# Expert output rows scattered to their tokens' choices during the expert stage, through a slot table, in place of gathers at the end

## The edit

The output rows go to `choice_rows`, which has one row for each token and choice, in the order of tile, choice and token. A table in DRAM, `slot_choices`, gives for each of the 8192 slots the row of `choice_rows` that it belongs to. It is first filled with each slot's own spare row (an empty slot's output goes there), and then, behind the 64 dispatch scatters, 64 further indirect DMAs of 128 elements of 4 bytes write the choices in. The sync engine reads it back into SBUF. After each half expert GpSimd scatters 128 rows of output by it; the sync engine's stores are gone. At the end the sync engine loads `choice_rows` in 16 plain loads of 1 MB into 4 buffers. `choice_rows` is cleared beforehand (16 MB), since dropped choices are never written. VectorE no longer computes the gather's row numbers.

```diff
-NGR = 12
+NGR = 4
...
-    expert_out = nc.dram_tensor("expert_rows", [SLOTS, D], F32, kind="Internal").ap()
+    choice_out = nc.dram_tensor("choice_rows", [NT * P * TOPK + SLOTS, D], F32, kind="Internal").ap()
+    slot_choice = nc.dram_tensor("slot_choices", [SLOTS + NT * P * TOPK, 1], U32, kind="Internal").ap()
...
                 for b in range(BATCH):
                     wait(sp, c_proj, 2 * b)
                     sp.dma_start(ctT, ctxT[b].rearrange("(k p) n -> p k n", p=P)).then_inc(ctxT_in, 16)
+                    if b == 0:
+                        sp.wait_ge(choices_ready, 1)
+                        sp.dma_start(slot_choice[0:SLOTS, :].rearrange("(c p) a -> p (c a)", p=P), slot_at,
+                                     allow_slow_non_contiguous=True).then_inc(slots_empty, 16)
+                        sp.wait_ge(zeroed, 1)
+                    for n in ((0,), (1,), (2, 3), ())[b]:
+                        clear_choices(n)
                     yield
...
             load_gate_up(0, 0)
             load_rows(0, 0)
             load_rows(1, 1)
             load_down(0, 0)
+            sp.wait_ge(slots_filled, 16 * NT * TOPK)
+            sp.dma_start(slot_at, slot_choice[0:SLOTS, :].rearrange("(c p) a -> p (c a)", p=P),
+                         allow_slow_non_contiguous=True).then_inc(slots_in, 16)
             sp.wait_ge(s_added, TPB * EARLY + TPB)
             sp.wait_ge(pairs_kept, 48)
             load_gate_up(1, 1)
             load_down(1, 1)
...
                 expert_dma(2 * i + 1, 1, False)
-                store_expert(2 * i, 0)
                 expert_dma(2 * i + 2, 0, False)
-                store_expert(2 * i + 1, 1)
...
+            def load_choices(T):
+                sp.dma_start(grow[T % NGR], choice_out[TOPK * P * T:TOPK * P * (T + 1), :].rearrange("(k p) c -> p k c", p=P)
+                             ).then_inc(back_in[T % NGR], 16)
...
+            for s in range(2):
+                sp.wait_ge(y_out[s], 16 * E)
+            for T in range(NGR):
+                load_choices(T)
+            for T in range(NT):
+                if T + NGR < NT:
+                    sp.wait_ge(combined, TOPK * (T + 1))
+                    load_choices(T + NGR)
+                store_rows(T)
...
                     pool.indirect_dma_start(
                         out=dispatched, out_offset=bass.IndirectOffsetOnAxis(ap=scatter_at[:, c:c + 1], axis=0),
                         in_=XR[:, T, :], in_offset=None).then_inc(scattered, 16)
-            pool.wait_ge(y_out[0], 16 * (E // 2) + 16)
-            pool.wait_ge(y_out[1], 16 * (E // 2) + 16)
-            for T in range(NT):
-                for k in range(TOPK):
-                    c = T * TOPK + k
-                    if c >= NGR:
-                        pool.wait_ge(combined, c - NGR + 1)
+            pool.wait_ge(slots_empty, 16)
+            for c in range(NT * TOPK):
+                pool.indirect_dma_start(
+                    out=slot_choice, out_offset=bass.IndirectOffsetOnAxis(ap=scatter_at[:, c:c + 1], axis=0),
+                    in_=own_choice[:, c:c + 1], in_offset=None).then_inc(slots_filled, 16)
+            pool.wait_ge(slots_in, 16)
+            for e in range(E):
+                for t in range(2):
+                    pool.wait_ge(e_y, 2 * e + t + 3)
                     pool.indirect_dma_start(
-                        out=grow[c % NGR], out_offset=None, in_=expert_out,
-                        in_offset=bass.IndirectOffsetOnAxis(ap=gather_at[:, c:c + 1], axis=0)).then_inc(gathered[c % NGR], 16)
+                        out=choice_out, out_offset=bass.IndirectOffsetOnAxis(ap=slot_at[:, 2 * e + t:2 * e + t + 1], axis=0),
+                        in_=ey[e % 2][:, t, :], in_offset=None).then_inc(y_out[e % 2], 16)
...
             def output(e, s, i):
-                wait(dve, y_out[s], 16 * i + 16)
+                wait(dve, y_out[s], 32 * i)
...
             def combine(c):
                 T = c // TOPK
-                dve.wait_ge(gathered[c % NGR], 16 * (c // NGR + 1))
-                dve.scalar_tensor_tensor(xtile(T), grow[c % NGR], choice_w[:, c:c + 1], xtile(T),
+                dve.wait_ge(back_in[T % NGR], 16 * (T // NGR + 1))
+                dve.scalar_tensor_tensor(xtile(T), grow[T % NGR][:, c % TOPK, :], choice_w[:, c:c + 1], xtile(T),
                                          ALU.mult, ALU.add).then_inc(combined, 1)
```

More of the change, by code:

```diff
@@ L119, in flamingo_block @@
         arena = sb("arena", [P, 27072], F32)
-        small = sb("small", [P, 720], F32)
-        small_u = sb("small_u", [P, 2 * NT * TOPK], U32)
+        small = sb("small", [P, 680], F32)
+        small_u = sb("small_u", [P, 3 * NT * TOPK], U32)
         def part(at, n):
@@ L137, in scal @@
             cursor[0] += n
-            assert cursor[0] <= 720
+            assert cursor[0] <= 680
             return small[:, cursor[0] - n:cursor[0]]
@@ L280, in flamingo_block @@
         y_out = [sem(f"y_out{s}") for s in range(2)]
-        gathered = [sem(f"gathered{s}") for s in range(NGR)]
+        back_in = [sem(f"back_in{s}") for s in range(NGR)]
+        choices_ready = sem("choices_ready")
+        slots_empty = sem("slots_empty")
+        slots_filled = sem("slots_filled")
+        slots_in = sem("slots_in")
         combined = sem("combined")
@@ L347, in flamingo_block @@
         scatter_at = small_u[:, 0:NT * TOPK]
-        gather_at = small_u[:, NT * TOPK:2 * NT * TOPK]
+        own_choice = small_u[:, NT * TOPK:2 * NT * TOPK]
+        slot_at = small_u[:, 2 * NT * TOPK:3 * NT * TOPK]
         def mean_of(s):
@@ L427, in flamingo_block @@
         ey = [part(17408 + 1024 * s, 1024).rearrange("p (c h) -> p c h", c=2) for s in range(2)]
-        grow = [rows_mem[:, 512 * s:512 * (s + 1)] for s in range(NGR)]
+        grow = [rows_mem[:, TOPK * D * s:TOPK * D * (s + 1)].rearrange("p (k c) -> p k c", k=TOPK) for s in range(NGR)]
         hS2 = part(5632, FSC * SEQ).bitcast(F16).rearrange("p (a j t) -> p a j t", a=2, j=FSC)
@@ L482, in clear_rows, with clear_choices @@
                              zero.bitcast(F16).unsqueeze(1).to_broadcast([P, rows // P, 2 * D])).then_inc(rows_cleared, 16)
+            def clear_choices(n):
+                rows = NT * P * TOPK // BATCH
+                sp.dma_start(choice_out[n * rows:(n + 1) * rows, :].rearrange("(n p) c -> p n c", p=P),
+                             zero.unsqueeze(1).to_broadcast([P, rows // P, D])).then_inc(rows_cleared, 16)
             def inputs_a():
@@ L523, in weights_s @@
             def weights_s():
-                sp.wait_ge(rows_cleared, 16 * BATCH)
+                sp.wait_ge(rows_cleared, 2 * 16 * BATCH)
                 sp.wait_ge(a_used, BATCH)
@@ L556, in load_rows @@
                                        dispatched[e * CAP:(e + 1) * CAP, :]).then_inc(er_in[s], 16)
-            def store_expert(e, s):
-                wait(sp, e_y, 2 * e + 4)
-                sp.dma_start(expert_out[e * CAP:(e + 1) * CAP, :].rearrange("(c p) h -> p c h", p=P), ey[s]).then_inc(y_out[s], 16)
             sp.wait_ge(sw_lo, NP)
@@ L603, in _, with store_rows @@
             early = 2 * (2 * EG + ED)
-            store_expert(E - 4, 0)
-            store_expert(E - 3, 1)
             sp.wait_ge(dn_lo, 2 * E)
             sp.dma_start(down_back[:, 0:early], shared_pairs[2][:, 0:early]).then_inc(pairs_back[1], 16)
-            store_expert(E - 2, 0)
             sp.wait_ge(e_down, 2 * E)
             sp.dma_start(down_back[:, early:], shared_pairs[2][:, early:]).then_inc(pairs_back[1], 16)
-            store_expert(E - 1, 1)
-            for T in range(NT):
+            def load_choices(T):
+                sp.dma_start(grow[T % NGR], choice_out[TOPK * P * T:TOPK * P * (T + 1), :].rearrange("(k p) c -> p k c", p=P)
+                             ).then_inc(back_in[T % NGR], 16)
+            def store_rows(T):
                 sp.wait_ge(combined, TOPK * (T + 1))
@@ L661, in _ @@
             pool.wait_ge(rows_back, 16)
-            pool.wait_ge(rows_cleared, 16 * BATCH)
+            pool.wait_ge(rows_cleared, 2 * 16 * BATCH)
             for T in range(NT):
@@ L1395, in _ @@
             dve.tensor_copy(identh[:, :], ident).then_inc(ident_ready, 1)
+            dve.tensor_scalar(choice_w.rearrange("p (t k) -> p t k", k=TOPK), spare, float(SLOTS), None, ALU.subtract)
+            dve.tensor_copy(slot_at.rearrange("p (t k) -> p t k", k=TOPK), spare)
+            dve.drain()
+            dve.tensor_copy(own_choice, choice_w).then_inc(choices_ready, 1)
             dve.sem_inc(s_h, 2)
@@ L1401, in _ @@
             dve.sem_inc(e_y, 2)
-            for s in range(2):
-                dve.sem_inc(y_out[s], 16)
             dve.wait_ge(tanh_ready, 1)
@@ L1750, in _ @@
             scan = [rt16[5], rt16[6]]
-            pos, ok, dest, low, trash, t0, kept_w = rcol
+            pos, ok, dest, _, _, t0, kept_w = rcol
             def route_shift():
@@ L1819, in route_index @@
```

(3 more changed lines are left out.)

## What the kernel has to compute

```python
w_topk, sel = jax.lax.top_k(probs, K)                 # K = 4 choices of each token
...
valid = pos < CAP                                      # pos: place of a choice in its expert's queue
dest = jnp.where(valid, pos, CAP)
buf = jnp.zeros((E, CAP + 1, Hq), x.dtype).at[sorted_e, dest].set(x[tok])
buf = buf[:, :CAP]
g = jnp.einsum('ech,ehf->ecf', buf, w_gate)
u = jnp.einsum('ech,ehf->ecf', buf, w_up)
y = jnp.einsum('ecf,efh->ech', jax.nn.silu(g) * u, w_down)
wv = w_topk.reshape(-1)[order] * valid.astype(x.dtype)
gath = y[sorted_e, jnp.minimum(pos, CAP - 1)]
out = jnp.zeros((T, Hq), x.dtype).at[tok].add(gath * wv[:, None])
sh = jax.nn.silu(x @ sw_gate) * (x @ sw_up) @ sw_down  # shared expert, of every token
sh = jax.nn.sigmoid(x @ w_shared_gate) * sh
out = out + sh
```

## Baseline

| | us |
|---|---|
| median of three runs | 1271.63 (1268.59 to 1272.83) |
| the profiled execution's own time | 1273.11 |
| its span in the profile | 1271.3 |
| TensorE busy, of the span | 1119.8 (88%) |
| VectorE busy | 802.2 (63%) |
| GpSimd busy | 165.0 (13%) |
| TensorE busy from 800 to 900 us | 100.00 |
| TensorE busy from 1255 to 1271.3 us | 0.00 |
| an addition of a gathered tile on VectorE (L1911), x64 | 0.751 each |
| a gather (L676), x64 | 0.960 median, 4.2 from issue to landing |
| a store of an output tile, 256 KB, x16 | 3.6 from issue to landing |

### Its profile

One profiled execution on the slowest core, in us unless ns is written; L12 is line 12 of the kernel. 1 busy time (PEld: TensorE's weight loads), 2 busy tenths in 40 slices (PEclk: granted clock), 3 DMA queues, 4 the chain that ended last, 5 costly groups with the idle time before them and its releaser, 6 DMA issues.

```text
span 1271.3 us, 16311 instructions
## 1 busy us (share of the span) xinstructions
PE 1119.8 (88%) x6418; PEld 668.9 (53%) x6436; DVE 802.2 (63%) x1411; ACT 585.6 (46%) x873; POOL 165.0 (13%) x163
## 2 busy tenths in 40 slices
PE   3558769989888786999999998999999999999994
PEld 2335445446444342454444444777877777785441
DVE  5676887987988854332351222777667677764765
ACT  3744744884868653430120212555555555552210
POOL 0000000000000000000047700000000000000775
PEclk8688889999999888999999998999999999999997
DMA  9240140117005107660025543999999999994777
GB/s 325 82 165 1 34 149 1 50 41 273 18 1 159 57 34 190 184 289 1 1 112 207 208 106 114 264 311 292 297 324 301 288 281 286 264 255 145 219 224 214
DMA packets 181388, 215.03 MB, mean 169 GB/s; under 512 B 90816, under 2 KB 126272, under 8 KB 180800
## 3 DMA queue, kind: packets, MB, share of 16 engines
q1 hardware_dynamic: 171072, 180.43, 47.2%
q0 software_dynamic: 10240, 33.56, 8.1%
HBM read 125.62 MB, written 67.37 MB: 152 GB/s over the span
## 4 chain that ended last, share of the span: by engine, by line
PE 51%; DVE 3%; DMA 2%; POOL 1%; ACT 1%; issue 1%; DVEq 0%; POOLq 0%
PE banks L1355 20%; PE banks L1311 14%; PE banks L1367 10%; PE banks L1334 7%; DMA rows_mem<-expert_rows,small_u 2%; DVE X L1911 1%; POOL rows_mem L676 1%; PE banks L1292 0%; DVE arena L1842 0%; DVEq L1913 0%; DVE arena L1845 0%; DVE arena L1874 0%; ACT arena L955 0%; ACT X L922 0%; DVE arena L1721 0%
## 5 line engine op out<-in xcount | busy, mean ns | idle before, releaser
L1355 PE MATMUL banks<-rows_mem,arena 128*128 128x256 f16 (+1 forms) x2304 | 259.4, 274 | 6.5 <-DVE arena L1874 5.6
L1355 PEld LDWEIGHTS banks<-rows_mem,arena 128*128 128x128 f16 (+1 forms) x2304 | 235.5, 107 | 32.9 <-issue 7.2
L1311 PE MATMUL banks<-rowsT_mem,arena 128*128 128x512 f16 x924 | 205.7, 383 | 8.4 <-DVE arena L1739 6.4
L1311 PEld LDWEIGHTS banks<-rowsT_mem,arena 128*128 128x128 f16 x924 | 91.0, 99 | 120.7 <-DVE arena L1739 7.3
L676 POOL DMA_INDIRECT rows_mem<-expert_rows,small_u x64 | 71.3, 1113 | 462.6 <-DMA expert_rows<-arena 443.4
L1367 PE MATMUL banks<-arena 128*128 128x512 f16 (+1 forms) x576 | 129.7, 379 | 0.4 <-DVE arena L1894 0.4
L1334 PE MATMUL banks<-arena 128*128 128x512 f16 x528 | 114.8, 379 | 1.1 <-DVE arena L1845 1.1
L952 ACT ACTIVATE arena<-banks 128x512 f32<-128x512 f32 x44 | 26.2, 596 | 181.0 <-PE banks L1311 181.0
L1842 DVE SCALAR_TENSOR_TENSOR arena<-banks,arena 128x512 f32<-128x512 f32 x44 | 30.4, 691 | 97.5 <-ACT arena L952 96.5
L1367 PEld LDWEIGHTS banks<-arena 128*128 128x128 f16 (+1 forms) x576 | 56.2, 98 | 61.9 <-issue 0.8
L984 ACT ACTIVATE arena<-banks 128x256 f32<-128x256 f32 (+1 forms) x96 | 36.8, 383 | 108.4 <-PE banks L1355 106.4
(11 more groups left out here) (200 smaller groups left out, 1554.9 us busy)
## 6 DMA issues: line engine op xcount, KB each, us to landing
dispatched_rows<-arena SPq DMA_DIRECT2D x4, 4096.0 KB, 14.6
expert_rows<-arena SPq DMA_DIRECT2D x32, 512.0 KB, 5.7
rows_mem<-in_L_ffn_w_gate_dram SPq DMA_DIRECT2D x16, 704.0 KB, 6.0
rows_mem<-in_L_ffn_w_up_dram SPq DMA_DIRECT2D x16, 704.0 KB, 7.4
arena<-in_L_ffn_w_gate_dram SPq DMA_DIRECT2D x16, 704.0 KB, 5.7
arena<-in_L_ffn_w_up_dram SPq DMA_DIRECT2D x16, 704.0 KB, 7.3
shared_pairs<-arena SPq DMA_DIRECT2D x3, 2816.0 KB, 23.9
rows_mem<-in_L_ffn_w_down_dram SPq DMA_DIRECT2D x16, 512.0 KB, 4.6
```

What stands on the lines that cost most here:

```text
L1311: last = pe.matmul(bank[gate_bank(b, c) + w], wt[:, wp, j, c * P:(c + 1) * P], XRT[:, b, xp, j, :], start=(n == 0 and j == 0), stop=(n == ...
L1355: last = pe.matmul(bank[2 + c][0:fn, w * CAP:(w + 1) * CAP], wt[:, wp, j, f0:f0 + fn], erT[s][:, xp, j, :], start=(n == 0 and j == 0), sto ...
```

## On the chip

The kernel now needs 2.4% more time.

The kernel takes 1302.91 us (median of 4 runs, 1302.17 to 1304.96) against 1271.8 us before: a ratio of 1.024, 95% interval 1.022 to 1.026. The profiled execution's span is 1303.1 us, against 1271.3 us.

A forecast was written before the change was run, and what follows sets the result against it. The prediction took TensorE to bound the expert stage and an order of waits the kernel's ends. It summed 1271.6 - 14 + 62 = 1320 us, put at 1318 us for a possibly faster table read, range 1288 to 1345 us.

The forecast's parts named there:

- The scatters take 82 us whatever their size, landed at 815 us: Head, on GpSimd behind the dispatch: 64 table scatters at 1.28 us each take 82 us, until 812 us, landed at 815 us.
- The table's read holds the sync engine 42 us: Head: reading 8192 elements of 4 bytes takes an estimated 42 us to issue, so expert 1's weights go out at 857 us.
- TensorE needs 20 us for expert 0 and would want expert 1 at 804 us: Head: TensorE starts expert 0 at 784.03 us, needs 72 x 0.274 = 20 us, and would want expert 1 at 804 us.
- The weights land 6 us after their issue and are split in 5 us: Head: expert 1's weights, out at 857 us, land 6 us later and are split in about 5 us: 868 us.
- The stall: Head: TensorE stands still about 62 us before expert 1, less if the table reads faster.
- Nothing later gives it back: Expert stage: the 62 us of TensorE standing still are not regained, since TensorE is 100% busy there.
- The tail saves 14 us: End: 16 plain loads replace 64 gathers, leaving one addition and one store after TensorE; end near 1257.5 us, 14 us saved.
- 0 to 10 us for the early part: Early part: table write and 16 MB more of clearing, where DMA engines are mostly idle, cost 0 to 10 us.

## Looking back

### Why the prediction was right in its direction, and where its sum was off

The main cause of the measured 31 us: GpSimd writes the slot table with 64 indirect DMAs, one every 1.29 us, behind the 64 of the dispatch; the sync engine waits for them and has the table read before it issues expert 1's weights, so these go out at 820.56 us and not at 779.20 us, and TensorE stands still for 40.94 us. With 32 of the 64 scatters (half of the choices left out of the sum) the wait is gone and the kernel took 1264.37 us against 1302.91. With the wait kept and only the read moved back, 34.7 of the 40.9 us stayed.

- *The scatters take 82 us whatever their size, landed at 815 us.* Right in the 82 us: 64 starts in 81 us, from 735.3 to 816.3 us, 0.958 us each for 4 bytes a row as for 2 KB. But the sync engine went on at 820.08 us; the 5 us are mostly the later start of the dispatch (652.9 us against 648.4).
- *The table's read holds the sync engine 42 us.* This step failed. Its issue took 0.38 us and it landed after 6.9 us; it cost about 4.9 us of the stall. I had divided the 2.61 us that the shared gate's 512 elements took to issue by their number. That issue followed right on one of 8.41 us, behind megabytes of loads: the time was most likely the queue's, not the elements'; no run isolates it.
- *TensorE needs 20 us for expert 0 and would want expert 1 at 804 us.* This failed too, the other way. 274 ns is how long one matmul is under way; they overlap, and 72 of them took 8.02 us where the granted clock was 1.00 (2.4 GHz); the busy time says it, as 259.4 us for 2304 is 0.113 us each. TensorE was done with expert 0's first matmuls at 798.45 us. The Trainium skill's "TensorE: Matmul & The Clock Gate", section "Back-to-back issue gap", gives N / 2.4 + 2.5 ns at full clock as the gap of an isolated matmul, by which an estimate for 256 columns is 109 ns, and another figure, 131 ns at 512 columns, for a stream of weight loads and matmuls. In this trace 8.02 us / 72 = 111 ns at 256 columns is close to the first, and 4.05 us / 18 = 225 ns at 512 columns is far from the second; the measurement decides.
- *The weights land 6 us after their issue and are split in 5 us.* 18.8 us passed from issue (820.56 us) to the first matmul (839.39 us). Part of it is that the gate's issue alone took 5.18 us behind the table's read; with the read moved back it took 0.38 us, and 14.6 us passed.
- The stall so came out as 40.9 us and not 64 (I expected expert 1 to start at 868 us and TensorE to be ready at 804; I wrote 62): the weights were issued 36.4 us earlier than I had it, 7.8 us more passed until the start, and TensorE was ready 5.6 us earlier.
- *Nothing later gives it back.* Right: each further expert took 11.75 us, in both kernels.
- *The tail saves 14 us.* Right: from expert 31's first matmul to the end 109.3 us in place of 123.2. But the end is 6.3 us after TensorE and not 5, and what fills it is mostly VectorE's backlog of additions; TensorE's own last stretch gave 1.2 us of it, which I had not counted.
- *0 to 10 us for the early part*, named but not in the sum. 4.9 us in the profiled runs. What makes them is not settled: with the first clears of the output rows moved to a later point they stayed, and kernels that are nearly the same up to there differ by as much.

That the range held the time is partly luck. The read's issue was put 41.5 us too high (42 us against the 0.48 us to the next issue), more than the whole stall came to; 18.4 us of errors the other way (the scatters 5.1 us later, 7.8 us more until the start, TensorE ready 5.6 us earlier) took back less than half of that. Only the tail's term and the scatters' were sized by the right mechanism.

A reading of mine from after the result fell in the runs: I held that only the place in the sync engine's order costs. Moved behind three experts, wait and read took the 40.9 us away, but the kernel was at 1288.75 us, 26 us above what I expected; moved between the second and the third expert, at 1280.94 us, where I expected 1263 to 1270. With only the read moved back, it was at 1315.38 us and not at 1298, as the output scatters then lacked the table. In these runs the table is complete only after 820 us, while output scatters need it, and waiting for it there holds back the next experts' rows. With half the scatters, complete at 775 us, nothing of this was seen. So for the tail's gain to remain, the table has to be off the weights' path, which is shown, and most likely complete before the experts start; that is argued, as no run completed the whole table earlier. Still open is why with wait and read behind three experts the rows kept coming late for most of the stage, with a DMA busy share of 1.08 to 1.15 in place of 0.9 to 1.0. A backlog that isn't made up would fit, but a nearly full DMA stage alone doesn't explain it: the kernel before had a share of 1.00 to 1.09 for most of the stage and no such wait, and no run isolates it.

### What to carry to other kernels

Before a table is built on the engine that also dispatches, count that engine's DMA starts and not their bytes: 64 scatters of 512 bytes cost GpSimd what 64 of 256 KB cost (0.958 us each against 0.960), and their place is fixed by what comes before them. A wait put into an in-order queue of loads is paid by everything behind it; check that what it waits for is complete by then, and that moving the wait back does not only starve its reader. Price an issue only from a row whose queue was empty, and a run of matmuls by busy time over count, never by the mean length of one.

### What the runs showed of the hardware that I had not expected

- An indirect DMA with 128 rows of 4 bytes holds GpSimd as long as one with rows of 2 KB: 0.958 against 0.960 us (medians of 64).
- A plain DMA of 8192 elements of 4 bytes, each strided by 512 bytes in DRAM, was issued in 0.38 us and landed in 6.9 us as a load; the store of the same shape early in the kernel, with a clear behind it, took 24.4 us.
- From the last table scatter's start to the sync engine's next step it took 3.8 us with the DMA engines idle (busy share 0.01) and 7.2 us beside the experts' loads (1.14), and single scatters held GpSimd for up to 2.26 us beside them, 0.96 us mostly.
- After the 40.94 us of idle time TensorE ran its next 72 matmuls in 9.89 us, where such 72 take 8.02 us at the 2.4 GHz level. The granted clock was 0.50 of it, the 1.2 GHz level, from 803 to 832 us, with TensorE idle, 0.80 on average from 839 to 849.5 us, and 1.00 from 850 us on.
